# A sort by one-hot products: sources on the lanes, wide tile operations, halved pairs

## The diff under test

The source moves from `tiles1` to `lanes`: a lane tile is now (is_equal, times the source), on GpSimd and on VectorE, and `tiles1` is a plain one-hot. VectorE makes it for five blocks in one tensor_tensor of 128x540, with one wait for all five. Both pairs of a SORT step are multiplied in halves. The type of each tile is worked out in SORT steps 2 and 4 in place of LINK steps 1 and 2. The first step's scales go ahead of the splitting of the bias. An unused second bias tile with its loads and its clearing goes. TensorE does 14 products of ones at the start.

```diff
-SPLIT = {PRE: (), SORT: (1,), LINK: (0, 1), MSG: (0, 1), BRIDGE: (0, 1), AGG: (0, 1), ROOT: (0, 1)}
+SPLIT = {PRE: (), SORT: (0, 1), LINK: (0, 1), MSG: (0, 1), BRIDGE: (0, 1), AGG: (0, 1), ROOT: (0, 1)}
+WARM = 14
...
+        def bank_free(eng, j):
+
+            if j.dense:
+                eng.wait_ge(fin_d, j.d + 1)
+            else:
+                eng.wait_ge(fin_e, j.e + 1)
...
                 sp.dma_start(bias_two[:, t, :], b1.broadcast_to([P, F])).then_inc(s_btwo, 16)
-                sp.dma_start(bias_agg[:, t, :], b1.broadcast_to([P, F])).then_inc(s_btwo, 16)
...
-            pool.wait_ge(s_cols, 1)
+            pool.wait_ge(s_cols, 2)
             for b in range(BLOCKS):
                 if not lanes_on_dve(b // BATCH):
                     wait(pool, s_perm, b + 1 - RING)
-                    G.tensor_scalar(lanes[:, b % RING, :], iota_f[:, :], coll[:, b:b + 1], None,
-                                    ALU.is_equal).then_inc(s_lane, 1)
+                    G.tensor_scalar(lanes[:, b % RING, :], iota_f[:, :], coll[:, b:b + 1], cols_[:, b:b + 1],
+                                    ALU.is_equal, ALU.mult).then_inc(s_lane, 1)
...
                 V.tensor_copy(coll[:, :], psP[:, 0:BLOCKS]).then_inc(s_cols, 1)
+                V.tensor_copy(cols_[:, :], psP[:, 2 * BLOCKS:3 * BLOCKS]).then_inc(s_cols, 1)
                 link(V.tensor_copy(colq[:, :], psP[:, BLOCKS:2 * BLOCKS]))
-                link(V.tensor_copy(cols_[:, :], psP[:, 2 * BLOCKS:3 * BLOCKS]))
+                dve.wait_ge(s_cols, 2)
...
             def one_hot_tiles(c):
-                for b in range(c * BATCH, (c + 1) * BATCH):
-                    wait(dve, s_perm, b + 1 - RING)
-                    if lanes_on_dve(c):
-                        V.tensor_scalar(lanes[:, b % RING, :], iota_f[:, :], coll[:, b:b + 1], None, ALU.is_equal)
-                    ins = V.tensor_scalar(tiles1[:, b % RING, :], iota_f[:, 0:TILES], colq[:, b:b + 1], cols_[:, b:b + 1],
-                                          ALU.is_equal, ALU.mult)
-                ins.then_inc(s_tile, 1)
+
+                wait(dve, s_perm, (c + 1) * BATCH - RING)
+                if lanes_on_dve(c):
+                    for b in range(c * BATCH, (c + 1) * BATCH):
+                        V.tensor_scalar(lanes[:, b % RING, :], iota_f[:, :], coll[:, b:b + 1], cols_[:, b:b + 1],
+                                        ALU.is_equal, ALU.mult)
+                tile_no = iota_f[:, 0:TILES].rearrange("p (b q) -> p b q", b=1).broadcast_to([P, BATCH, TILES])
+                own = colq[:, c * BATCH:(c + 1) * BATCH].rearrange("p (b a) -> p b a", a=1).broadcast_to([P, BATCH, TILES])
+                V.tensor_tensor(tiles1[:, c * BATCH % RING:c * BATCH % RING + BATCH, :], tile_no, own,
+                                ALU.is_equal).then_inc(s_tile, 1)
...
-            def clear_lane():
-                dve.wait_ge(s_btwo, 64)
-                V.memset(bias_agg[0:1, :, :], 0.0).then_inc(s_lane0, 1)
-
...
             bn(pl.step(0), range(PAIRS))
+            scales(pl.step(0))
             bias_parts()
-            scales(pl.step(0))
...
-                if st.s == 2:
-                    clear_lane()
-                if st.s == LINK0 + 1:
+                if st.s == SORT0 + 2:
                     types_of_tiles()
-                if st.s == LINK0 + 2:
+                if st.s == SORT0 + 4:
                     pack_types()
...
+            pe.wait_ge(s_pool, 3)
+            for _ in range(WARM):
+                MM(psP[:, 0:P], ones_all[:, :], ones_all[:, :], start=True, stop=True)
             pe.wait_ge(s_pool, 12)
...
-                    if i == 0 and st.s == LINK0 + 2:
+                    if i == 0 and st.s == SORT0 + 4:
                         turn_types()
```

More of the change, by code:

```diff
@@ L34 @@
 ORDER = {MSG: "EDEDE", AGG: "EDED"}
-SPLIT = {PRE: (), SORT: (1,), LINK: (0, 1), MSG: (0, 1), BRIDGE: (0, 1), AGG: (0, 1), ROOT: (0, 1)}
-SEEDED_EDGES = ()
+SPLIT = {PRE: (), SORT: (0, 1), LINK: (0, 1), MSG: (0, 1), BRIDGE: (0, 1), AGG: (0, 1), ROOT: (0, 1)}
 SEEDED = {PRE: (), SORT: (0, 1), LINK: (0, 1), MSG: (0, 1), BRIDGE: (0, 1), AGG: (0, 1), ROOT: (1,)}
 PRE_STEPS, LINK_STEPS, BRIDGE_STEPS = 4, 6, 4
+WARM = 14
 GTILES = MSLOTS * MTILES
@@ L109, in __init__ @@
                 j = Job(len(self.jobs), st, pair, is_dense, dense if is_dense else edges, split, halves,
-                        seeds, pair in SEEDED[st.kind] if is_dense else st.kind == AGG and pair in SEEDED_EDGES)
+                        seeds, is_dense and pair in SEEDED[st.kind])
                 dense, edges, split = dense + is_dense, edges + (not is_dense), split + halves
@@ L169, in build @@
         bias_two = sb("bias_two", [P, 2, F])
-        bias_agg = sb("bias_agg", [P, 2, F])
         ones_all = sb("ones_all", [P, P], BF16)
@@ L268, in build @@
         s_btwo = sem("s_btwo")
-        s_lane0 = sem("s_lane0")
         seeds = sem("seeds")
@@ L555, in seed @@
                 if j.b == 0:
[L556 to L559, removed]
+                    act.wait_ge(s_btwo, 32)
+                bank_free(act, pl.job(j.n - PSLOTS))
+                A.activation(psO[j.n % PSLOTS][:, :, :], bias_two[:, :, :], ACT.Copy).then_inc(seeds, 1)
             deviations(pl.step(0))
@@ L1016, in product @@
                 pe.wait_ge(hT_ready, j.n + 1)
-                old = pl.job(j.n - PSLOTS)
-                if old:
-                    pe.wait_ge(fin_d if old.dense else fin_e, (old.d if old.dense else old.e) + 1)
+                if j.n >= PSLOTS:
+                    bank_free(pe, pl.job(j.n - PSLOTS))
                 if j.seeded:
```

## What the kernel has to compute

```python
h = jnp.maximum(_layernorm(x, axis=-1), 0.0)
seg = dst * r + edge_type
sums = jax.ops.segment_sum(h[src], seg, num_segments=n * r)
cnt = jax.ops.segment_sum(jnp.ones_like(src, dtype=x.dtype), seg, num_segments=n * r)
mean = (sums / jnp.maximum(cnt, 1.0)[:, None]).reshape(n, r, fin)
out = jnp.einsum('nri,rio->no', mean, W) + h @ W_root + bias
x = x + jax.nn.relu(out)
```

## Baseline

| | |
|---|---|
| time, median of 3 runs | 724.4 us (724.38 to 724.44) |
| the profiled execution's own time | 725.88 us |
| its span | 724.1 us |
| busy over the span | PE 94%, DVE 89%, ACT 82%, POOL 63% |
| chain that ended last, whole span | PE 74%, DVE 19%, issue 2%, ACT 2% |
| chain from 0 to 88.8 us | VectorE work nearly throughout, from 9.5 us on |
| chain from 88.8 to 102.1 us | PE: turns, products and sort products, back to back |
| chain in LINK: first pair's finish (L853) of four steps at | 106.17, 110.59, 115.50, 119.42 us: 4.42, 4.91 and 3.92 us apart |
| 40 to 90 us, busy in each 10 us | PE 9.86 to 10.00, DVE 9.93 to 9.97, POOL 9.78 to 10.00 |
| granted TensorE clock from 0 to 130 us | 1.00 |

### Its profile

One profiled execution on the slowest core, in us unless ns is written; L12 is line 12 of the kernel. 1 busy time (PEld: TensorE's weight loads), 2 busy tenths in 40 slices (PEclk: granted clock), 3 DMA queues, 4 the chain that ended last, 5 costly groups with the idle time before them and its releaser, 6 DMA issues.

```text
span 724.1 us, 15868 instructions
## 1 busy us (share of the span) xinstructions
PE 680.3 (94%) x5021; PEld 640.3 (88%) x5021; DVE 641.2 (89%) x1381; ACT 591.4 (82%) x1257; POOL 453.8 (63%) x519
## 2 busy tenths in 40 slices
PE   4899998899999999998999999999999999999990
PEld 3789998799898889997899999999999999999990
DVE  6999999788989998769999999999999889999980
ACT  4566688788887878888888898888888889999970
POOL 2099927545877777746777777777677776522221
PEclk9999999999999999999999999999999999999996
DMA  6854559778778778978777787777776779999741
GB/s 188 302 208 169 175 202 330 251 225 282 261 258 274 249 255 246 331 261 304 269 233 247 229 247 245 235 250 251 238 230 216 244 237 340 336 308 303 256 172 51
DMA packets 68902, 179.38 MB, mean 248 GB/s; under 512 B 10493, under 2 KB 27544, under 8 KB 68822
## 3 DMA queue, kind: packets, MB, share of 16 engines
q1 hardware_dynamic: 48870, 125.79, 51.6%
q0 software_dynamic: 19536, 51.79, 22.7%
q10 hardware_dynamic: 416, 0.79, 0.3%
HBM read 101.34 MB, written 78.56 MB: 248 GB/s over the span
## 4 chain that ended last, share of the span: by engine, by line
PE 74%; DVE 19%; issue 2%; ACT 2%; DMA 1%; POOL 0%; SPq 0%; POOLq 0%; DVEq 0%
PE psO L1042 40%; PE psT L1003 15%; PE psO L1026 11%; PE psO L1055 6%; DVE raw L613 4%; DVE xr L853 3%; DVE tiles L704 3%; PE psO L1031 2%; DVE hT_b L845 2%; DMA xr<-in_x_dram 1%; ACT h L530 1%; PE psR L992 1%; DVE gs L857 1%; DVE back L766 1%; DVE rank L763 1%
## 5 line engine op out<-in xcount | busy, mean ns | idle before, releaser
L530 ACT ACTIVATE h<-xr,nmean,rstd 128x256 f32<-128x256 f32 x392 | 212.3, 590 | 31.6 <-DVE nmean L623 31.2
L1003 PE MATMUL psT<-ident,h 128*128 128x128 f32 x1200 | 182.2, 275 | 11.5 <-ACT h L530 11.1
L1042 PE MATMUL psO<-wr_a,hT_a 128*128 128x256 f32 x912 | 172.1, 310 | 0.0
L1003 PEld LDWEIGHTS psT<-ident,h 128*128 128x128 f32 x1200 | 145.3, 142 | 28.5 <-issue 10.4
L845 DVE TENSOR_TENSOR hT_b<-psT,hT_a 128x512 fp32r<-128x512 f32 x228 | 155.3, 681 | 16.3 <-ACT hT_a L538 15.5
L1042 PE MATMUL psO<-wr_a,hT_b 128*128 128x256 f32 x912 | 148.2, 285 | 10.7 <-DVE hT_b L845 10.5
L502 POOL DMA_INDIRECT out_dram<-orow,oidx x99 | 97.5, 984 | 92.1 <-issue 48.4
L446 POOL DMA_INDIRECT gs<-in_x_dram,gidx x108 | 110.1, 1020 | 61.2 <-issue 31.7
L853 DVE SCALAR_TENSOR_TENSOR xr<-psO,xr 128x512 f32<-128x512 f32 x196 | 133.7, 682 | 16.2 <-PE psO L1042 15.4
L1042 PE MATMUL psO<-wr_b,hT_a 128*128 128x256 f32 x912 | 145.5, 282 | 0.0
L538 ACT ACTIVATE hT_a<-psT 128x512 fp32r<-128x512 f32 x228 | 133.3, 585 | 11.4 <-PE psT L1003 9.4
(11 more groups left out here) (171 smaller groups left out, 709.4 us busy)
## 6 DMA issues: line engine op xcount, KB each, us to landing
out_dram<-xr SPq DMA_DIRECT2D x98, 512.0 KB, 3.4
xr<-in_x_dram SPq DMA_DIRECT2D x97, 512.0 KB, 5.9
msgs<-gs SPq DMA_DIRECT2D x18, 768.0 KB, 4.8
smat<-dsts SPq DMA_DIRECT2D x25, 256.0 KB, 5.7
w_sb<-in_L_gnn_W_dram SPq DMA_DIRECT2D x2, 1024.0 KB, 11.7
gs<-in_x_dram,gidx POOLq DMA_INDIRECT x108, 3.9
orow<-in_x_dram,gidx POOLq DMA_INDIRECT x100, 3.9
gs<-msgs,midx POOLq DMA_INDIRECT x100, 4.3
```

The costliest lines, as they stand in the source:

```text
L530: ins = A.activation(h[j.n % 2][:, c, :], rows1, ACT.Relu, scale=rstd[u][:, t:t + 1], bias=nmean[u][:, t:t + 1])
L1003: ins = nc.tensor.transpose(psT[j.n % 2][:, t * KC + k, :], h[j.n % 2][:, t, k * P:(k + 1) * P], ident[:, :])
L1042: ins = MM(psO[v][:, t, :], left[u][:, t * KC + k, :], right[:, k, :], start=False, stop=(not j.agg and i == len(terms) - 1 and t == 1 and ...
```

## Measured

The kernel now needs 1.9% more time.

The changed kernel takes 738.1 us (median of 4 runs, 737.45 to 739.69) where the kernel before took 724.39 (4 runs, 723.96 to 724.44). The ratio is 1.0188, 95% interval 1.0173 to 1.0203: the change makes the kernel 13.7 us slower. The profiles show one execution of each: of the kernel before one of 725.88 us, 1.5 above its median, and of the changed kernel its shortest, 737.45.

A forecast was written before the change was run, and what follows sets the result against it. With VectorE relieved, TensorE was taken to set the sort's pace. Sort 3.0, start 0.8 and linking steps 1.5, less 1.5 for GpSimd's lanes, made 3.8 us saved: 720.6 us, range 716.5 to 727.

The forecast's parts named there:

- GpSimd's longer lane: Sort: GpSimd's lanes gain an operation and a scalar read; against some 8 us of slack, allowed to cost 1.5 us.
- The strongest other side: Sort: wide VectorE operations hold GpSimd 12 us, longer lanes add 6; about 728 us; any slower outcome had chance 0.25.
- VectorE's relief: Sort: one wide operation, 0.65 us, replaces five tiles at 1.43; VectorE gains about 1.5 us a step, pays 0.59.
- TensorE's 0.30 us a step: Sort: a halved pair of products takes 1.43 us against 1.73 for a whole one, so TensorE gains 0.30 a step.
- the 3.0 us for ten steps: Sort: with VectorE relieved TensorE sets the pace, and its gain over 10 steps is at most 3.0 us.
- The start: Before the sort: a possibly shorter first product and the cleared lane (0.48 us) gone from the chain, counted as 0.8 us.
- a gain from warming: Start: warming TensorE may cut VectorE's 1.36 us idle before the 3.62 us first product ends, or not; within the 0.8.
- The linking steps: After losing their type tasks, steps of 4.42 and 4.91 us come near the next one's 3.92, gaining 1.5 us.

## Afterwards

### Why the prediction was wrong

The prediction was 720.6 us, faster by 3.8; measured is 738.1, slower by 13.7.

- **GpSimd's longer lane was taken to cost 1.5 us. This step failed, and it is the main cause of the outcome.** The prediction saw that each of GpSimd's 90 lanes would gain an operation and a scalar read, and that GpSimd had some 8 us of slack; it gave no price to the lane and set a small sum for it. The median lane went from 602 to 792 ns, and one lane every 0.589 us became one every 0.864, so the last began at 112.9 us and not at 89.2, 23.7 us later. That is three times the slack, and the rest stood on the path: the sorted list came at 116.8 us in place of 102.7. With the second operation taken out of the lanes and all else of the change kept, the list came at 100.5 us, earlier than before the change.
- **The strongest other side, 728 us, was right in kind and wrong in its shares.** It named the same two causes, a longer lane and GpSimd held by the wide VectorE operations. It priced the lane at 0.07 us more, for which it had no row, and the holding at 12 us. The lane costs 0.19 us more, 17 us over 90 lanes. The holding costs 6.9 us at the list: with the tile numbers read from PSUM, so that the wide operation had one SBUF input, no lane took over 887 ns (1364 before that), the list came at 109.9 us, and the kernel took 732.07 us against 725.69 for the kernel before on that chip. The holding cost this much only because the lanes had no slack left: with one-operation lanes beside the same wide operations, single lanes took up to 1354 ns and the list was not late. Together the two ended the lanes at 113.7 us, not near 107.
- **VectorE's relief was there, and was spent.** A wide operation took 0.71 us, not 0.65, still half of the 1.43 it replaces. VectorE's busy time in the 10 us from 40 us on fell from 9.93 to 6.28 us. It bought nothing because GpSimd was next: an engine at 10.00 of 10 us busy had little to give.
- **TensorE's 0.30 us a step was right in size; the 3.0 us for ten steps did not show.** With one-operation lanes the chain shows TensorE at 2 x (1.10 + 0.44 + 1.43) = 5.94 us a step; before it was 6.24, one product of the two being 1.73. But even there GpSimd's lanes were the chain until 55.57 us, and from first lane to list that kernel took 65.1 us where the kernel before took 65.9. In the changed kernel TensorE waited for lanes instead.
- **The start: 0.8 us came out, in part by luck; a gain from warming is not shown.** The first lane began at 36.0 us, before at 36.8. Of this 0.57 us were there when VectorE began its second batch of statistics (8.94 us, before 9.51), because a load landed sooner. In the kernels with narrow tiles put back and with tile numbers in PSUM, whose start is the same, that batch began at 9.59 and 9.65 us and the first lane at 36.6 and 36.7. After that batch the cleared lane (0.48 us) is gone, and the copy of the sources (0.18) now stands ahead of the lanes. The first product took 3.62 us in both, though the 14 products of ones ran from 1.99 us; TensorE stood idle for 4.03 us between them and its first turns at 7.70, and for 1.87 us ahead of the product. The profiles' windows show a granted clock of 1.00 from the span's start, but the first record of it (the 2.4 GHz level) begins at 17.7 us before and at 16.3 after, behind the product in both; ahead of it there is no record. In the kernel with one-operation lanes and wide tiles it begins at 14.3 us, and there the product took 3.02 us; with narrow tiles put back, or tile numbers in PSUM, it begins at 17.7 again, with the same products of ones. What moves it was not tried.
- **The linking steps gave 0.9 us, not 1.5.** Relieved of the type tasks they came to 4.03, 4.16 and 4.17 us, not down to 3.92, as the chain there went from VectorE to ScalarE. Nor was the step of 3.92 us a measure of a step without type tasks: it followed a long one of 4.91, and with the packing of the types put back there were again 4.99 and 3.91 us in a row.

Between a list 14.1 us late and an end 11.6 us late lie that 0.9 us and 1.5 us in the second message step, where TensorE's granted clock had been 0.83 before the change and was 1.00 after it. The prediction had no term for it, and it may be chance.

### What to carry to other kernels

Where three engines run level, work moved off one is work on the next: price the row that gets longer as carefully as the one that goes, count it over all its instances, and set it against that engine's slack at the place where its last result is wanted. For an engine at 10.00 of 10 us busy the slack is only the lead of its last result, here 8 us against 90 lanes, 0.09 us for each. And read the maximum beside the median: 792 ns and 1364 ns told of two causes, which the kernel with one input in PSUM parted.

### What the runs showed of the hardware that was not expected

A GpSimd tensor_scalar over 128x128 fp32 took 601 ns (median of 90) with one comparison, 715 with a multiplication by a constant behind it, and 794 with a multiplication by a scalar per partition: the second operation is not free, and where its factor comes from counts as well. On VectorE the same step, a lane with a second operation and its scalar, took 386 ns (median of 10) in place of 300.

A VectorE tensor_tensor of 709 to 712 ns lengthened single GpSimd instructions from 794 to as much as 1364 ns when both its inputs lay in SBUF, and none took over 887 when one lay in PSUM; its own median was the same either way, its longest 800 ns with both in SBUF and 720 with one.
